# Feed-forward layers: the products of rotated queries and keys with their inverse norms on GpSimd in place of VectorE

### What is the reference?

```python
def attn_layer(x, Wqkv, qs, ksc, Wo):
    q, k, v = split_heads(x @ Wqkv)              # 16 heads of 64
    q = l2norm(q) * qs
    k = l2norm(k) * ksc
    q = q * cos * scale + rotate_half(q) * sin * scale
    k = k * cos / scale + rotate_half(k) * sin / scale
    return local_attention(q, k, v) @ Wo         # window 32, looks one window back

def ffn_layer(x, g, bln, W1, b1, W2, b2):
    xn = (x - mu) / sqrt(var + 1e-05) * g + bln
    a, gate = split(xn @ W1 + b1)
    return a * gelu(gate) @ W2 + b2

for i in range(6):
    x = attn_layer(shift_tokens(x), ...) + x
    x = ffn_layer(shift_tokens(x), ...) + x
```

### Which lines change?

The two products move, as they are, from VectorE's list into GpSimd's. In `first_part` GpSimd refines, scales the keys, scales the queries and then goes on to the next query sum; in `second_part` it refines, scales the queries, sums the keys and scales them. VectorE's wait for the roots moves back to just ahead of the layer norm's product, the one user of roots that it keeps, and `roots_shift`, which overwrites the roots, gets waits for the products before it.

```diff
--- before.py
+++ after.py
@@ -1545,10 +1545,20 @@
                     ch.do(pool.tensor_tensor(y, p, y, ALU.mult))
                     pool.sem_inc(s["roots_done"], 1)
 
+                def scale_q(n):
+                    pool.wait_ge(s["q_summed"], i[n] + 1)
+                    pool.tensor_tensor(heads(qc[:]), heads(qc[:]), wide(rr[:, 0:HEADS]), ALU.mult)\
+                        .then_inc(s["q_scaled"], 1)
+
+                def scale_k(n):
+                    pool.wait_ge(s["k_summed"], n + 1)
+                    pool.tensor_tensor(heads(kc[:]), heads(kc[:]), wide(rr[:, HEADS:2 * HEADS]), ALU.mult)\
+                        .then_inc(s["k_scaled"], 1)
+
                 def clear_v2():
                     ch.after()
-                    pool.wait_ge(s["q_summed"], 1)
-                    pool.wait_ge(s["k_summed"], 1)
+                    pool.wait_ge(s["q_scaled"], 1)
+                    pool.wait_ge(s["k_scaled"], 1)
                     pool.wait_ge(l1["y_kept"], len(plan.outs))
                     for b in range(2):
                         for a in range(2):
@@ -1564,6 +1574,10 @@
                         add_k(n + 1, 1)
                     if real(n + 1) or whole(n - 2):
                         refine(sums(plan, n + 1, n - 2), n + 1 + 1)
+                    if real(n + 1):
+                        scale_k(n + 1)
+                    if whole(n + 1):
+                        scale_q(n + 1)
                     if whole(n + 2):
                         add_q(n + 2, 0)
                     if n == -1:
@@ -2054,8 +2071,13 @@
                     ch.after()
                     ch.mark(dve.tensor_scalar(ss[:, r], ss[:, r], L2_TINY, None, ALU.max))
 
-                def roots_shift(r):
+                def roots_shift(r, n):
+
                     ch.after()
+                    if 0 < n <= N:
+                        dve.wait_ge(s["k_scaled"], n)
+                        if i[n] > 0:
+                            dve.wait_ge(s["q_scaled"], i[n])
                     ch.mark(rsqrt_shift(dve, rr[:, r], ss[:, r]))
 
                 def roots_guess(r):
@@ -2064,16 +2086,6 @@
 
                 def roots_done(k):
                     dve.wait_ge(s["roots_done"], k)
-
-                def scale_q(n):
-                    dve.wait_ge(s["q_summed"], i[n] + 1)
-                    dve.tensor_tensor(heads(qc[:]), heads(qc[:]), wide(rr[:, 0:HEADS]), ALU.mult)\
-                        .then_inc(s["q_scaled"], 1)
-
-                def scale_k(n):
-                    dve.wait_ge(s["k_summed"], n + 1)
-                    dve.tensor_tensor(heads(kc[:]), heads(kc[:]), wide(rr[:, HEADS:2 * HEADS]), ALU.mult)\
-                        .then_inc(s["k_scaled"], 1)
 
                 def normalize_x(m):
                     if i[m] > 0:
@@ -2134,18 +2146,14 @@
                 def first_part(n):
                     if whole(n - 1):
                         output(n - 1)
-                    if real(n + 1) or whole(n - 2):
-                        roots_done(n + 1 + 1)
-                    if real(n + 1):
-                        scale_k(n + 1)
                     if whole(n - 3):
                         add(n - 3)
                     if whole(n):
                         divide(n, 1)
+                    if real(n + 1) or whole(n - 2):
+                        roots_done(n + 1 + 1)
                     if whole(n - 2):
                         normalize_x(n - 2)
-                    if whole(n + 1):
-                        scale_q(n + 1)
                     if whole(n - 1):
                         norm_x(n - 1)
                     if real(n + 2) and (n + 2 == 0 or steps[n + 2][0] > steps[n + 2 - 1][0]):
@@ -2166,7 +2174,7 @@
                     if whole(n + 1):
                         maxima(n + 1, 1)
                     if real(n + 2) or whole(n - 1):
-                        roots_shift(sums(plan, n + 2, n - 1))
+                        roots_shift(sums(plan, n + 2, n - 1), n + 2)
                         roots_guess(sums(plan, n + 2, n - 1))
                     if whole(n + 1):
                         add_up(n + 1, 0)
```

### What did one profiled run look like?

One profiled execution on the slowest core, in us unless ns is written; L12 is line 12 of the kernel. 1 busy time (PEld: TensorE's weight loads), 2 busy tenths in 40 slices (PEclk: granted clock), 3 DMA queues, 4 the chain that ended last, 5 costly groups with the idle time before them and its releaser, 6 DMA issues.

```text
span 1022.3 us, 24867 instructions; the slowest of 8 cores (1016.4 to 1022.3 us)
## 1 busy us (share of the span) xinstructions
PE 834.7 (82%) x9828; PEld 561.5 (55%) x9828; DVE 842.1 (82%) x1791; ACT 609.8 (60%) x1118; POOL 362.0 (35%) x610
## 2 busy tenths in 40 slices
PE   1678877877888888568989999789899899989984
PEld 0325555555664556345656666455566566656663
DVE  4998889888727688778999998689899999999962
ACT  1565767777874653145666666466666666666651
POOL 7158830000003322463444343434343344434420
PEclk9999999999999998789999999999999999999995
DMA  6600000000000000212111431043214411521110
GB/s 172 160 0 1 3 3 3 3 2 2 3 2 1 2 1 4 100 42 76 51 43 42 135 95 42 9 129 72 63 43 132 97 42 48 152 71 43 43 43 8
DMA packets 35242, 50.63 MB, mean 50 GB/s; under 512 B 6960, under 2 KB 19502, under 8 KB 34350
## 3 DMA queue, kind: packets, MB, share of 16 engines
q1 hardware_dynamic: 28358, 38.46, 14.5%
q10 hardware_dynamic: 6760, 10.48, 3.3%
HBM read 21.45 MB, written 0.20 MB: 21 GB/s over the span
## 4 chain that ended last, share of the span: by engine, by line
DVE 46%; PE 26%; issue 10%; ACT 9%; POOL 7%; DMA 1%; SPq 1%; DVEq 0%; POOLq 0%; ACTq 0%
DVE mxh L804 8%; PE pO L628 4%; PE pS L603 3%; DVE ss L2038 3%; DVE qc L2021 3%; ACT sqb L1602 3%; DVE kc L2075 3%; ACT sqa L1602 3%; PE PF L1885 3%; DVE t2k L2022 2%; DVE H L2120 2%; DVE qc L2070 2%; DVE XA L2130 2%; DVE kc L2021 2%; PE PR L1768 2%
## 5 line engine op out<-in xcount | busy, mean ns | idle before, releaser
L1768 PE MATMUL PR<-Wqkv,XA 128*128 128x512 f32 x320 | 173.8, 626 | 32.2 <-ACT sqa L1602 16.7
L804 DVE TENSOR_REDUCE mxh<-pS 128x1 f32<-128x512 f32 x256 | 159.1, 682 | 17.8 <-PE pS L603 16.8
L510 ACT ACTIVATE PT<-pE 128x512 f32<-128x512 f32 x256 | 135.2, 607 | 35.9 <-PE pE L616 34.7
L1521 POOL TENSOR_TENSOR qc<-qc,t2q 128x512 f32<-128x512 f32 x52 | 65.2, 1276 | 171.8 <-DVE t2q L2022 171.8
L1521 POOL TENSOR_TENSOR kc<-kc,t2k 128x512 f32<-128x512 f32 x54 | 92.9, 1741 | 80.8 <-DVE t2k L2022 80.8
L616 PE MATMUL pE<-qTe,kT 64*128 64x128 bf16 x1024 | 83.5, 223 | 7.5 <-ACT PT L510 7.1
L1768 PEld LDWEIGHTS PR<-Wqkv,XA 128*128 128x128 f32 x320 | 49.3, 194 | 48.7 <-issue 43.7
L1622 ACT ACTIVATE qT<-PS 128x512 f32<-128x512 f32 x52 | 31.1, 597 | 73.4 <-PE PS L1784 73.4
L628 PE MATMUL pO<-PT,Vaug 128*9 128x128 f32 x2048 | 69.0, 278 | 0.0
L1632 ACT ACTIVATE kT<-PS 64x512 f32<-64x512 f32 x108 | 63.8, 590 | 6.7 <-PE PS L1784 3.8
L616 PEld LDWEIGHTS pE<-qTe,kT 64*128 64x128 bf16 x1024 | 56.9, 96 | 15.2 <-ACT PT L510 12.4
(11 more groups left out here) (300 smaller groups left out, 2032.5 us busy)
## 6 DMA issues: line engine op xcount, KB each, us to landing
V<-V SPq DMA_DIRECT2D x156, 128.0 KB, 2.4
V<-V SPq DMA_DIRECT2D x104, 64.0 KB, 2.1
Wqkv<-in_L_ffn_Wqkv ACTq DMA_DIRECT2D x4, 1536.0 KB, 7.1
Wqkv<-in_L_ffn_Wqkv SPq DMA_DIRECT2D x2, 1536.0 KB, 8.8
Wo<-in_L_ffn_Wo ACTq DMA_DIRECT2D x4, 512.0 KB, 10.4
W<-in_L_ffn_W ACTq DMA_DIRECT2D x4, 341.0 KB
Wo<-in_L_ffn_Wo SPq DMA_DIRECT2D x2, 512.0 KB, 9.9
W<-in_L_ffn_W SPq DMA_DIRECT2D x2, 341.0 KB
```

What stands on the lines that cost most here:

```text
L510: act.activation(PT[:, (n * HEADS + h) % RING, 4 * part:4 * part + 4], pE[:, e % BANKS], ACT.Exp, scale=SCALE0).then_inc(s["exp_done"], 1)
L804: dve.tensor_reduce(mxh[:, h, a:a + 1], pS[:, j % BANKS, :], AX_X, ALU.max).then_inc(s["max_done"], 1)
L1521: ins = pool.tensor_tensor(dst, dst, halves(t2[:])[:, :, e, :], ALU.add)
L1768: pe.matmul(PR[:, h, :], tile(XA, n), Wqkv[:, l % 2, c:c + 512], start=True, stop=True)\
```

### How fast was the old version?

| | |
|---|---|
| time, median of 3 | 1023.34 us |
| profiled execution, span of its slowest core (core 7) | 1022.3 us |
| span of even cores 0, 2, 4, 6 | 1017.0, 1019.0, 1016.4, 1018.5 us |
| span of odd cores 1, 3, 5, 7 | 1019.8, 1020.6, 1020.9, 1022.3 us |
| busy: TensorE, VectorE, ScalarE, GpSimd | 82%, 82%, 60%, 35% |
| share of the chain that ended last: VectorE, TensorE, issue, ScalarE, GpSimd | 46%, 26%, 10%, 9%, 7% |

### What did the forecast say?

Even cores, slowed by the serial refinement and product path, were to set the time: about 1018 us plus 26 to 36 us, 1037 to 1055, slightly discounted. Predicted 1037 us, range 990 to 1060.

### Did it help?

Slower: a run takes 0.71% more time than it did.

| | before | after |
|---|---|---|
| time, median of 5 | 1025.87 us | 1033.3 us |
| ratio, 95% interval | | 1.0071, 1.0048 to 1.0094 |
| even cores, spans | 1016.4 to 1019.0 us (mean 1017.7) | 1029.2 to 1031.3 us (mean 1030.2) |
| odd cores, spans | 1019.8 to 1022.3 us (mean 1020.9) | 1000.6 to 1008.7 us (mean 1003.5) |

The kernel is 0.7% slower. The two programs went apart: in the profiled executions, from which the spans are, the even cores lost 12.5 us, the odd cores gained 17.4 us, and the slowest core counts. (The median of before is higher than at the head of this document because two more runs joined it; one run of before, at 1066.04 us, was disturbed.)

A forecast was written before the change was run, and what follows sets the result against it.

The forecast's parts named there:

- The split between the cores: Odd cores gain about 40 us over 26 tiles, even cores end at 1037 to 1055 us; the slowest core counts.
- The forecast's own sum for the even cores: Even cores stood at about 1018 us; 24 tiles at 1.1 us more make 26 us, up to 36.
- the discount: Whole-kernel forecast lowered a little, by no stated amount, since no even core's rows were read.
- The loss a tile: Even cores, each tile but the first of a layer: 1.1 to 1.5 us more.
- the serial path from guess to scaled queries: Even cores: refinement, key product, then query product, 3.5 + 2 x 2.7 = 8.9 us, against 7.4 before.
- the 2.6 to 3.0 us scaled up from the additions: Cost of a full product on GpSimd, from half-width additions at 1.28 and 1.74 us; 5.2 to 6.0 a tile.
- The second half of that step: Even cores: ScalarE's key copies start about 1.2 us later, holding up query copies and squares VectorE waits for.
- The first tile of a layer: Even cores: exempt from the 1.1 to 1.5 us loss, as building the tables hides it.
- The odd cores' gain: Odd cores: 1.5 to 2 us less a tile, about 40 us over 26 tiles.
- the reading that VectorE is the tight engine there: Feed-forward stretch: groups shown idle 0.7 to 2.2 us in 530; the change takes 2.65 us a tile off VectorE.
- a somewhat slower GpSimd product: GpSimd's key additions, 1.74 us for half the width, overlapped VectorE's query product; query additions need 1.28.

### Why was the prediction right, and where its steps were wrong?

The main cause: on the even cores, which now set the time, the key product became later. There GpSimd does it behind the root refinement in 1.90 us, and the scaled keys come 5.44 us after the first guess of the inverse roots in place of 5.11. What sets an even core's tile leads through them: key transpose, four ScalarE copies, the query transpose behind them, projection, square, rotation. The period, the time from one tile to the next, went from 20.01 to 20.36 us. Of the 12.5 us that the even cores lost in the mean, 5.1 lie in the steady stretch and 6.8 at the start of the layers (5.2 and 7.0 on core 0). Of these 7.0 us, 3.5 come from VectorE operations of the attention block that were held by the two GpSimd products, and 2.3 from the later keys of the next three tiles. With the key product back on VectorE and GpSimd's query product held until it is done, the keys were back at 5.11 us, the period at 20.01 us, the start at its old length, and the kernel took 1017.94 us, ratio 0.9898, where the whole change gave 1.0071.

- **The split between the cores held.** The forecast was that odd cores gain, even cores lose, and the slowest core, now an even one, makes the kernel slightly slower. Odd cores went from 1020.9 to 1003.5 us in the mean, even cores from 1017.7 to 1030.2 us.
- **The size came out near by luck.** The time was forecast at 1037 us and came out at 1033.3 us. The forecast's own sum for the even cores, 24 tiles at 1.1 to 1.5 us, gives 1044 to 1054 us; it was then lowered because no row of an even core had been read. The steady tiles lost 5.2 us in place of 26 to 36, and a start that had no term lost 7.0. Too much for the tiles, nothing for the start and the discount together came near.
- **The loss a tile was sized by a wrong path.** The prediction counted the serial path from guess to scaled queries, 8.9 us against 7.4 before, and took 1.1 to 1.5 us a tile. Measured, that path is 7.31 us against 7.91: it got shorter. A product costs 1.90 us, not the 2.6 to 3.0 us scaled up from the additions, whose operands are strided halves; and before the change the VectorE work ahead of it was 0.5 us longer than counted. With the query product back on VectorE the queries came 0.67 us earlier still and the period stayed at 20.33 us. The Trainium skill, GPSIMD Engine Reference, section "Elementwise — side-by-side cycle accounting", puts a two-input elementwise operation at about 2.6 cycles an element at 1.2 GHz; an estimate from that is 1024 x 2.6 / 1.2 = 2.2 us, and the trace has 1.90.
- **The second half of that step was the real mechanism.** It said that ScalarE's key copies start later and hold up what VectorE waits for. They do, but by 0.33 us and not by 1.2 us, and the ordinary tile lost 0.35 us.
- **The first tile of a layer held.** It was forecast to lose nothing, as the building of the tables is hidden. It even gained: 20.80 to 20.36 us, as long as any other tile. With the key product back on VectorE, the keys as early as before and only the query product taken off VectorE, it took 20.08 us: before the change VectorE's own work had made this tile longer, and the change takes some of it away.
- **The start was missed.** The forecast had no term for it, and it is the larger part: 7.0 us on core 0, from the first to the fifth guess. Of it 3.5 us are the two small VectorE operations of the attention block that were held; with the first products put behind that block they took 0.17 us each again and the kernel 1029.58 us. What is left of the start lies tile by tile as follows (core 0, time from one guess to the next; the third column is the kernel with the first products put behind the attention block):

| | before | after | first products later | keys scaled after the guess, before and after |
|---|---|---|---|---|
| first to second | 32.28 us | 36.05 us | 32.60 us | |
| second to third | 22.96 us | 24.64 us | 24.64 us | 8.05, 8.84 us |
| third to fourth | 19.52 us | 20.29 us | 20.28 us | 4.60, 5.38 us |
| fourth to fifth | 19.59 us | 20.36 us | 20.35 us | 4.67, 5.46 us |

In the last two rows, at a granted clock of 1.00, the tile is longer by as much as the keys are later, 0.8 us each. If the same holds in the row above, 0.8 of its 1.7 us are the keys too, and 0.9 us are left. There TensorE's clock fell once more after the change. The kernel before has one fall to the lower of the clock's two levels (1.2 and 2.4 GHz) around the second guess, 3.4 us long on core 0 and 6.8 us on core 2; both cores took the same time from the second to the third guess (22.96 and 22.97 us). The kernel after has such a fall and, ten microseconds later, a second one of 3.4 us. What a second fall costs can be estimated from the kernel with the query product back on VectorE: on cores 0 and 2 it lasted 3.4 us and second to third guess took 25.69 and 25.61 us, on cores 4 and 6 it lasted 6.8 us and they took 26.70 and 26.81, with the keys equally late on all four (9.8 us after the guess). So 3.4 us at the lower level cost about 1.1 us, which fits the 0.9 us left; no run took the clock apart from the keys there.

TensorE's clock at this point, in stretches of core 0 (from:to, length, then busy us of PE, PEld, DVE, ACT and POOL, granted clock, DMA share, GB/s; the clock is a mean of the two levels). Before the change, with its one fall in the first row:

```profile
392.00:400.00 8.00, 5.55 (x74) 3.87 (x74) 4.12 (x9) 2.78 (x5) 7.31 (x12) 0.79 0.02 5
400.00:408.00 8.00, 5.39 (x53) 3.64 (x57) 4.41 (x6) 4.88 (x10) 0.65 (x3) 1.00 0.49 127
```

After it, with two:

```profile
392.00:400.00 8.00, 3.19 (x10) 1.18 (x8) 7.91 (x11) 2.94 (x5) 7.77 (x5) 1.00 0.09 26
400.00:408.00 8.00, 5.75 (x74) 3.92 (x74) 3.06 (x7) 2.28 (x4) 6.99 (x15) 0.79 0.13 31
408.00:416.00 8.00, 6.83 (x57) 4.92 (x57) 1.58 (x3) 5.15 (x9) 2.98 (x2) 0.79 0.39 103
```

- **The odd cores' gain was forecast at 1.5 to 2 us a tile, 40 us; it was 17.4 us.** In the later layers an ordinary tile went from 20.43 to 20.05 us and the first tile of a layer from 22.0 to 22.9 us to 20.7 to 20.9. The step that failed is the reading that VectorE is the tight engine there. It rested on three groups with little idle time; all of VectorE was busy for 465.2 us of the 530 (480 to 1010 us of core 7), so it already waited for 2.5 us a tile. It was 2.65 us a tile freer after the change, but another chain ends there: layer norm's product, its transpose, the feed-forward products on TensorE between those of the attention, the residual, and the projection of the next layer from it. In the groups of core 7 after the change, 480 to 1010 us, VectorE waits 32.7 us ahead of the query rotation, 23.5 of them for that projection (10.1 us in all before the change), and 35.8 us ahead of the gated product for the feed-forward products (9.4 before). No run changed the odd program, so this chain is read, not shown by experiment. The group:

```profile
L2038 DVE TENSOR_TENSOR qc<-PR,t_cos_q 128x512 f32<-128x512 f32 x46 | 31.8, 692 | 32.7 <-PE PR L1785 23.5 <-ACT sqa L1619 9.0
```

That VectorE and GpSimd shut each other out was in the forecast only as a somewhat slower GpSimd product, though the rows it was built on showed both sides of it: on the odd core the query product took 1.42 us and the key product of the same size 1.23, and the key additions 1.74 us and the query additions 1.28. It decides which placement works. With the key product on VectorE and the query product on GpSimd at the same time, VectorE's product took 2.63 us in place of 1.22 and the kernel 1057.19 us; with one wait that keeps them apart it took 1.23 us and the kernel 1017.94 us. The Trainium skill, SBUF — State Buffer, section "Who interferes with whom", says that a VectorE instruction with two SBUF inputs and a GpSimd instruction that reads SBUF exclude each other for a whole instruction, whichever started first going through. The trace agrees: 1.84 us for a 128x16 VectorE operation that takes 0.17 alone, and 1.18 us for a 128x32 GpSimd operation that takes 0.25, while a VectorE product ran.

### What carries over to other kernels?

Before work is moved from the fullest engine to an idle one, find which of the moved results the next stage waits for last, in every program that the cores run, and give the target engine that one first. When VectorE's operation reads two tensors from SBUF, or a tile and a column as the layer norm's product did here, and GpSimd's reads SBUF too, count an overlap as a queue: put the one on the path first and let the other wait for it explicitly. An order that is good in the steady stretch must be read once more at its start, where the same operations meet another block's short chains.

### What did the runs show of the hardware?

- VectorE operations with two tensors from SBUF were held for as long as a GpSimd product ran: two of 128x16 at 1.84 and 1.82 us (0.17 alone), a 128x1024 product at 2.63 us (1.22 alone). The layer norm's product, one tile times a column, averaged 0.68 us where it began while GpSimd had 0.6 us of its product left (0.28 without one); after the change it began 0.2 us before the end of one and took 0.29.
- The other way round, a small GpSimd operation was held until VectorE's product ended, 1.18 us for one that takes 0.25. After the change, core 0:

```profile
365.48 1.21 DVE L1365 TENSOR_TENSOR og<-o,gs 128x1024 f32<-128x1024 f32 x1
365.61 1.18 POOL L1540 TENSOR_TENSOR tn<-rr 128x32 f32<-128x32 f32 x1
```

- Not every overlap was a queue. A VectorE reduction that reads one tensor from SBUF took its usual 1.21 us in the middle of GpSimd's query additions:

```profile
702.09 2.51 POOL L1521 TENSOR_TENSOR qc<-qc,t2q 128x512 f32<-128x512 f32 x2 [5.28 <-DVE t2q L2039]
...
703.18 1.21 DVE L2055 TENSOR_REDUCE ss<-sqa 128x16 f32<-128x1024 f32 x1
```

- A GpSimd product of 128x1024 f32 with one value per 64 elements took 1.90 us, less than the two additions of 128x512 with strided halves, 2.50 us together.
